# A four-layer graph network: turns of the matrix by row tiles, zeros in PE's waits, and graph 3's last state turned back in two parts

## The diff under test

The wake has 7 matmuls on zeros in place of 10; 6 more stand ahead of the square and 4 ahead of graph 0's first hop. The turn of the matrix is done by row tiles of the result, each in a bank of its own and with its own high and low copy, tile 1 first. The square and its rest come ahead of graph 0's turn. For graph 3 the state of the last step is not formed: `kept` is turned back, and added to `x1` in place with -0.25, then `lifted` is turned back, and added with 0.5. Graph 3's row maxima and their biases are taken for each half of the columns by itself. The lists of turns and the banks are reordered elsewhere too.

```diff
-WAKES = 10
+WAKES = 7
+KEEP = {'power0': 6, 'hop0_a': 4}
...
 VECTOR
-    stats0:0 adj_lo norm0:0 stats0:1 adj_t_lo h0_lo:0 norm0:1 bias_lo stats0:2 stats0:3 power0_lo h0_lo:1 norm0:2
+    adj_t_lo:0.1 stats0:0 adj_lo adj_t_lo:0.0 norm0:0 stats0:1 h0_lo:0 power0_lo norm0:1 stats0:2 bias_lo stats0:3
...
-    variance:2 kept:3.4 lift:3.4 state:3.4 inv_t0:1 shift:2 values_t0:1 x2:3 inv_t1:1 stats2:3 values_t1:1
+    variance:2 kept:3.4 lift:3.4 shift:2 inv_t0:1 x1_kept:3 values_t0:1 inv_t1:1 x2:3 values_t1:1 stats2:3
...
-    scores_t1:3 peak:3 nbias:3 norm3_dve:2 inv_t0:3 values_t0:3 inv_t1:3 values_t1:3 result:1 h3_lo:2 x3:3 stats3:3
+    scores_t1:3 peak_t0:3 nbias_t0:3 peak_t1:3 nbias_t1:3 norm3_dve:2 inv_t0:3 values_t0:3 inv_t1:3 values_t1:3
 SCALAR
-    adj_hi adj_t_hi h0_hi:0 h0_turned:0 bias_hi power0_hi power0_copy h0_turned:1 hops0_a h0_hi:1 hops0_b h0_hi:2
-    h0_hi:3 h0_turned:2 power1_hi gate_hi hops0:1 hops0:2 h1_hi:0 state0:0 state_hi:0.0 m_hi:0.0 h1_hi:1 h0_turned:3
+    adj_hi adj_t_hi:0.1 adj_t_hi:0.0 h0_hi:0 power0_hi power0_copy h0_turned:0 bias_hi h0_hi:1 h0_turned:1 hops0_a
+    hops0_b hops0:1 h0_turned:2 h0_hi:2 warm gate_hi h0_hi:3 hops0:2 power1_hi h1_hi:0 state0:0 state_hi:0.0
...
 TENSOR
-    wake@0 turn_adj@3 turn0:0@0 power0@5 power0_rest hop0_a@3 turn0:1@2 hop0_a_low out0:0@0 power1@6 out0:1@3
-    hop0_b@5 hop0:1@7 turn0:2@4 out0_hops:0 hop0_low:1 hop0:2@2 hop0_low:2 out0_hops:1 out0:2@4 turn1:0@5
+    wake@0 turn_adj:0.1@3 turn_adj:0.0@7 power0@2 power0_rest turn0:0@5 hop0_a@3 hop0_a_low power1@5 hop0_b@4
+    turn0:1@6 hop0:1@2 out0:0@1 hop0_low:1 out0_hops:0 turn0:2@4 out0:1@6 out0_hops:1 hop0:2@0 hop0_low:2 turn0:3@1
...
-    w5:3.4@5 w34:3.4 u5:3.4 var:2@4 turn3:0@7 row:2@1 hop3:0@2 back:3@4 hop3_low:0 hop3_c:0@5 attend_t0:1@7
+    w4_low:3.4 column:2@0 w5:3.4@4 w34:3.4 u5:3.4 var:2@1 hop3:0@3 back_kept:3@7 row:2@0 back:3@5 turn3:0@2
...
 POOL
-    pick var_eps0:0 rstd0:0 var_eps0:1 rstd0:1 cheb0 var_eps0:2 var_eps0:3 rstd0:2 rstd0:3 gate_sums var_eps1:0
+    var_eps0:0 rstd0:0 pick var_eps0:1 rstd0:1 cheb0 var_eps0:2 rstd0:2 var_eps0:3 rstd0:3 gate_sums var_eps1:0
...
+                def x1_kept(g, k):
+                    dve.wait_ge(back_kept_sum, at("back_kept", g))
+                    dve.scalar_tensor_tensor(x1[g], bank("back_kept", g)[:, 0:N], -0.25, x1[g], ALU.mult, ALU.add).then_inc(x1_kept_set, 1)
+
                 def x2_step(g, k):
                     dve.wait_ge(back_sum, at("back", g))
+                    if ("x1_kept", g, 0) in count:
+                        dve.wait_ge(x1_kept_set, at("x1_kept", g))
                     dve.scalar_tensor_tensor(x2[g], bank("back", g)[:, 0:N], 0.5, x1[g], ALU.mult, ALU.add).then_inc(x2_set, 1)
...
+                def peak_half(t):
+                    def step(g, k):
+                        dve.wait_ge(scores_set[t], at(f"scores_t{t}", g))
+                        dve.scalar_tensor_tensor(peak[g][:, t:t + 1], top[g][:, t:t + 1], LEAK, top[g][:, t:t + 1], ALU.mult, ALU.max).then_inc(peak_half_set[t], 1)
...
                 def adj_t_high(g, k):
-                    act.wait_ge(adj_t_sum, 1)
-                    act.activation(adj_tr_hi, bank("turn_adj").rearrange("p (t n) -> p t n", t=NT), ACT.Copy).then_inc(adj_t_hi_set, 1)
+                    act.wait_ge(adj_t_sum, at("turn_adj", 0, k))
+                    act.activation(adj_tr_hi[:, k, :], bank("turn_adj", 0, k)[:, 0:N], ACT.Copy).then_inc(adj_t_hi_set, 1)
...
+                def on_zeros(out, times):
+                    zeros = nc.const_aps.tensor(0.0, (P, P), F32)
+                    for _ in range(times):
+                        pe.matmul(out[:, 0:P], zeros, zeros, start=True, stop=False, skip_group_check=True)
+
                 def turn_adj(g, k):
-                    out = take("turn_adj", 0, 0, adj_t_lo_set, 1)
+                    out = take("turn_adj", 0, k, adj_t_lo_set, at("adj_t_lo", 0, k))
                     pe.wait_ge(ident_set, 1)
                     for t in range(NT):
                         pe.wait_ge(adj_landed[t], 16)
-                        for r in range(NT):
-                            last = pe.transpose(out[:, r * N + t * P:r * N + (t + 1) * P], adj_nat[:, t, r * P:(r + 1) * P], ident[:])
+                        last = pe.transpose(tiles(out, t), adj_nat[:, t, k * P:(k + 1) * P], ident[:])
                     last.then_inc(adj_t_sum, 1)
 
                 def power0(g, k):
                     out = take("power0", 0, 0, adj2_set, 1)
+                    on_zeros(out, KEEP["power0"])
                     pe.wait_ge(adj_hi_set, NT)
-                    pe.wait_ge(adj_t_hi_set, 1)
+                    pe.wait_ge(adj_t_hi_set, NT)
                     node_product(out, adj_tr_hi, adj_nat_hi, True)
...
                 def hop0_a(g, k):
                     out = take("hop0_a", g, k, hops0_a_set, at("hops0_a", g))
+                    on_zeros(out, KEEP["hop0_a"] if g == 0 else 0)
...
+                def back_kept(g, k):
+                    out = take("back_kept", g, k, x1_kept_set, at("x1_kept", g))
+                    pe.wait_ge(kept_set, at("kept", g, STEPS - 1))
+                    turn(out, kept[g], back_kept_sum)
+
                 def back(g, k):
                     out = take("back", g, k, x2_set, at("x2", g))
-                    state_ready(pe, g, STEPS)
-                    turn(out, state[g], back_sum)
+                    if ("back_kept", g, 0) in count:
+                        pe.wait_ge(lifted_set, at("lift", g, STEPS - 1))
+                        turn(out, lifted[g], back_sum)
+                    else:
+                        state_ready(pe, g, STEPS)
+                        turn(out, state[g], back_sum)
```

More of the change, by code:

```diff
@@ L46 @@
 VECTOR = """
-    stats0:0 adj_lo norm0:0 stats0:1 adj_t_lo h0_lo:0 norm0:1 bias_lo stats0:2 stats0:3 power0_lo h0_lo:1 norm0:2
[L48 to L60, removed]
-    stats3:0 var_eps3:0 shift:1 m_lo:3.4 scores_t0:1 scores_t1:1 rh:3.4 spread:2 peak:1 square:2 nbias:1 h3_lo:0
@@ new lines @@
+    h0_lo:1 norm0:2 norm0:3 x1:0 stats1:0 h0_lo:2 x1:1 h0_lo:3 stats1:1 norm1:0 gate_lo ht_lo:0.0 norm1:1 x1:2
+    stats1:2 m_lo:0.0 power1_lo ht_lo:1.0 rh:0.0 norm1:2 kept:0.0 lift:0.0 state:0.0 ht_lo:2.0 m_lo:1.0 ht_lo:0.1
+    rh:1.0 m_lo:2.0 m_lo:0.1 kept:1.0 lift:1.0 rh:0.1 state:1.0 rh:2.0 kept:0.1 lift:0.1 state:0.1 ht_lo:1.1
+    kept:2.0 lift:2.0 x1:3 ht_lo:0.2 state:2.0 stats1:3 m_lo:1.1 m_lo:0.2 ht_lo:2.1 norm1:3 rh:0.2 rh:1.1 ht_lo:3.0
+    m_lo:2.1 kept:1.1 kept:0.2 lift:0.2 state:0.2 rh:2.1 lift:1.1 m_lo:3.0 state:1.1 ht_lo:0.3 kept:2.1 rh:3.0
@@ new lines @@
+    m_lo:0.3 lift:2.1 ht_lo:1.2 state:2.1 rh:0.3 kept:3.0 m_lo:1.2 kept:0.3 ht_lo:2.2 lift:0.3 state:0.3 lift:3.0
+    rh:1.2 m_lo:2.2 state:3.0 ht_lo:0.4 kept:1.2 rh:2.2 lift:1.2 m_lo:0.4 ht_lo:3.1 state:1.2 kept:2.2 lift:2.2
+    rh:0.4 state:2.2 m_lo:3.1 ht_lo:1.3 kept:0.4 lift:0.4 ht_lo:2.3 state:0.4 rh:3.1 m_lo:1.3 kept:3.1 x2:0 stats2:0
+    m_lo:2.3 var_eps2:0 lift:3.1 rh:1.3 state:3.1 rh:2.3 kept:1.3 lift:1.3 ht_lo:3.2 state:1.3 kept:2.3 lift:2.3
+    m_lo:3.2 state:2.3 ht_lo:1.4 spread:0 square:0 rh:3.2 variance:0 m_lo:1.4 ht_lo:2.4 shift:0 kept:3.2 lift:3.2
@@ new lines @@
+    state:3.2 rh:1.4 scores_t0:0 scores_t1:0 m_lo:2.4 kept:1.4 ht_lo:3.3 lift:1.4 peak:0 state:1.4 rh:2.4 m_lo:3.3
+    x2:1 nbias:0 stats2:1 kept:2.4 var_eps2:1 lift:2.4 state:2.4 inv_t0:0 rh:3.3 values_t0:0 x2:2 inv_t1:0 stats2:2
+    values_t1:0 var_eps2:2 power2_lo kept:3.3 lift:3.3 state:3.3 spread:1 square:1 x3:0 variance:1 ht_lo:3.4
+    stats3:0 var_eps3:0 shift:1 m_lo:3.4 scores_t0:1 scores_t1:1 rh:3.4 spread:2 peak:1 square:2 nbias:1 h3_lo:0
+    variance:2 kept:3.4 lift:3.4 shift:2 inv_t0:1 x1_kept:3 values_t0:1 inv_t1:1 x2:3 values_t1:1 stats2:3
@@ L67 @@
+    scores_t0:2 var_eps2:3 scores_t1:2 peak:2 x3:1 nbias:2 norm2_dve:3 stats3:1 var_eps3:1 inv_t0:2 values_t0:2
+    result:0 inv_t1:2 spread:3 square:3 values_t1:2 variance:3 h3_lo:1 shift:3 x3:2 stats3:2 scores_t0:3 var_eps3:2
+    scores_t1:3 peak_t0:3 nbias_t0:3 peak_t1:3 nbias_t1:3 norm3_dve:2 inv_t0:3 values_t0:3 inv_t1:3 values_t1:3
+    h3_lo:2 x3:3 stats3:3 var_eps3:3 result:1 norm3_dve:3 h3_lo:3 result:2 result:3
 """
 SCALAR = """
-    adj_hi adj_t_hi h0_hi:0 h0_turned:0 bias_hi power0_hi power0_copy h0_turned:1 hops0_a h0_hi:1 hops0_b h0_hi:2
@@ new lines @@
+    h0_turned:3 m_hi:0.0 h1_hi:1 state0:1 r_gate:0.0 state_hi:1.0 hops0:3 z_gate:0.0 cand:0.0 h1_hi:2 m_hi:1.0
+    state0:2 state_hi:0.1 state_hi:2.0 ht_hi:0.1 r_gate:1.0 m_hi:2.0 m_hi:0.1 z_gate:1.0 cand:1.0 r_gate:0.1
+    r_gate:2.0 z_gate:0.1 cand:0.1 ht_hi:1.1 state_hi:1.1 z_gate:2.0 cand:2.0 ht_hi:0.2 state_hi:0.2 m_hi:1.1
+    m_hi:0.2 ht_hi:2.1 r_gate:1.1 r_gate:0.2 state_hi:2.1 h1_hi:3 m_hi:2.1 z_gate:1.1 z_gate:0.2 cand:0.2 state0:3
+    state_hi:3.0 r_gate:2.1 cand:1.1 m_hi:3.0 ht_hi:0.3 z_gate:2.1 state_hi:0.3 r_gate:3.0 cand:2.1 m_hi:0.3
@@ new lines @@
```

(92 more changed lines are left out.)

28 lines of the change are left out of this document (3 added, 25 removed).

## What the kernel has to compute

```python
h = maximum(layernorm(x), 0); x = x + relu([h, A^T h, 2 A^T A^T h - h, A^T h, 2 A^T A^T h - h] @ Theta1 + bias)   # layer 0
h = maximum(layernorm(x), 0)                                                                   # layer 1, five steps
for _ in range(5):
    m = adj @ h
    z = sigmoid([m, m] @ w3.T + w3_b + h @ u3.T + u3_b)
    r = sigmoid([m, m] @ w4.T + w4_b + h @ u3.T + u3_b)
    hv = tanh([m, m] @ w5.T + w5_b + (r * h) @ u5.T + u5_b)
    h = (1 - z) * h + z * hv
x = x + h
h = maximum(layernorm(x), 0)                                                                   # layer 2
e = (h @ a_i)[:, :, None] + (h @ a_j)[:, None, :]
e = (e - mean(e)) * rsqrt(var(e) + 1e-14) * adj + adj
x = x + sigmoid(einsum('bij,bjd->bid', softmax(leaky_relu(e, 0.2), axis=1), h))
h = maximum(layernorm(x), 0)                                                                   # layer 3
x = x + [h, A h, A A h, A A A h, A h, A A h, A A A h] @ weight_1
```

## Where the time went without the edit

| | |
|---|---|
| time, median of 3 runs | 117.08 us (117.02 to 117.2) |
| profiled execution, time | 116.51 us |
| profiled execution, span of the slowest core | 114.7 us (all cores 112.1 to 114.7) |
| PE busy | 107.3 us (94%) |
| VectorE (DVE) busy | 88.5 us (77%) |
| ScalarE (ACT) busy | 78.4 us (68%) |
| GpSimd (POOL) busy | 47.2 us (41%) |
| chain that ended last | PE 80%, issue 8%, POOL 4%, DVE 4%, ACT 2% |

### One profiled run, no edit

The page is one execution under the profiler, slowest core; times in us unless marked ns, Lnnn a source line. Parts: engine busy times, 40 slices in busy tenths (PEclk is TensorE's granted clock), DMA queues, the critical chain, the costliest instruction groups (busy, mean ns, idle before and its releaser), DMA issues.

```text
span 114.7 us, 2511 instructions; the slowest of 8 cores (112.1 to 114.7 us)
## 1 busy us (share of the span) xinstructions
PE 107.3 (94%) x790; PEld 101.2 (88%) x790; DVE 88.5 (77%) x258; ACT 78.4 (68%) x213; POOL 47.2 (41%) x88
## 2 busy tenths in 40 slices
...
DMA packets 2361, 3.09 MB, mean 27 GB/s; under 512 B 523, under 2 KB 1836, under 8 KB 2348
## 3 DMA queue, kind: packets, MB, share of 16 engines
...
...
## 4 chain that ended last, share of the span: by engine, by line
PE 80%; issue 8%; POOL 4%; DVE 4%; ACT 2%; POOLq 0%; DVEq 0%
PE psum L775 15%; PE psum L788 9%; PE psum L793 8%; PE psum L798 8%; PE psum L961 8%; PE psum L794 7%; PE psum L782 7%; PE psum L768 7%; PE psum L808 3%; PE psum L1005 2%; PE psum L981 2%; POOL rstd L358 1%; DVE y L449 1%; PE psum L989 1%; PE psum L978 1%
## 5 line engine op out<-in xcount | busy, mean ns | idle before, releaser
L373 POOL TENSOR_TENSOR state_lo<-state,state_hi 128x256 fp32r<-128x256 f32 x20 | 15.3, 763 | 29.7 <-ACT state_hi L661 29.7
L793 PE MATMUL psum<-m_hi,gate_hi 128*128 128x256 f32 x60 | 18.6, 310 | 0.0
L358 POOL TENSOR_TENSOR rstd<-var_eps,minus_half 128x2 f32<-128x2 f32 x16 | 11.8, 737 | 13.5 <-DVE var_eps L442 13.0
L798 PE MATMUL psum<-m_lo,gate_hi 128*128 128x256 f32 x60 | 17.0, 287 | 0.0
L794 PE MATMUL psum<-m_hi,gate_lo 128*128 128x256 f32 x60 | 16.8, 280 | 0.0
L434 DVE BATCH_NORM_STATS2 moments_of<-x 128x6 f32<-128x256 f32 x16 | 6.8, 432 | 7.1 <-DMA x<-x 6.8
L674 ACT ACTIVATE r_gate<-psum,gate_b 128x256 f32<-128x256 f32 x20 | 9.4, 475 | 4.3 <-PE psum L798 4.0
L961 PE MATMUL psum<-rh,gate_u 128*128 128x256 f32 x40 | 12.0, 382 | 0.2 <-DVE rh L483 0.2
L501 DVE SCALAR_TENSOR_TENSOR state<-kept,lifted 128x256 f32<-128x256 f32 x20 | 11.5, 575 | 0.3
L775 PE MATMUL psum<-both_tr_hi,ht_hi 128*128 128x256 f32 x40 | 11.6, 313 | 0.0
L798 PEld LDWEIGHTS psum<-m_lo,gate_hi 128*128 128x128 f32 x60 | 11.3, 189 | 0.4 <-DVE m_lo L399 0.4
...
## 6 DMA issues: line engine op xcount, KB each, us to landing
...
```

Of the source, the lines that this page charges most:

```text
L358: pool.tensor_tensor(rstd[layer][g], var_eps[layer][g], minus_half[:], ALU.pow).then_inc(rstd_set[layer], 1)
L373: pool.tensor_tensor(state_lo[g], state[g], state_hi[g].bitcast(F32), ALU.subtract).then_inc(state_lo_set, 1)
L793: pe.matmul(out, gate_hi[:, which, :], v_hi, start=start, stop=False, skip_group_check=True)
L798: return pe.matmul(out, gate_hi[:, which, :], v_lo, start=False, stop=False, skip_group_check=True)
```

## Forecast, written ahead of the run

PE was taken to bound the kernel from 9.28 us on. Gains of 1.8 (clock), 0.9 (early square) and 0.3 (tail), less 0.9 (zeros), 0.3 (waits) and 0.22 (turns), net about 1.6: 115.4 us, range 114.2 to 116.5.

## Measured

The kernel now needs 1.5% less time.

The changed kernel takes 115.35 us (115.29 to 115.41, four runs) against 117.13 us (117.02 to 117.2) before: a ratio of 0.9849, 95% interval 0.9811 to 0.9887. The two profiled executions stand nearer to each other: 116.51 us before (span 114.7) and 115.41 us after (span 113.6).

What follows compares the result with a forecast made beforehand.

Steps and rivals of the forecast that it cites:

- PE sets the end from 9.28 us on: Whole kernel: PE is busy in nearly every row from 9.28 us to the last matmul at 112.06 us.
- The full clock comes at about 9 us instead of 12.9, worth 1.8 us: Head: zeros fill most of PE's gap, so about 3.6 us of work at half rate becomes 1.8.
- Of the square 0.9 us is done early, against 0.9 us of zeros ahead of the first hop and 0.3 us of new waits: Head: 0.9 of the square's 1.3 us precedes 9.28; against it, zeros up to 0.9 and copy waits about 0.3.
- The extra turn for graph 3 costs 0.22 us, the shorter chain and the halved row maxima give back 0.3 us: Graph 3's extra pair of turns costs 0.22 us; in the tail, 0.3 of PE's 0.67 us idle may come back.
- The way to the other side: small waits in the steady stretch that eat 2 us: Steady stretch: reordered turns put waits between matmuls, 2 us over a hundred; then 117.5 us. Chance of slower: 0.09.

## Looking back

### Why the prediction was right in the whole, and off in its terms

The main cause of the 1.8 us: the head of the changed kernel fills PE's wait for graph 0's norm with zeros and with the square of the matrix, and this brings two gains, both ended by 26 us, when ScalarE starts the first candidate state of layer 1. Timed again, the whole change gave 1.3 us (ratio 0.9886 against 0.9849).

The first gain is the order. The new order alone, without any of its new zeros, took 0.54% less time than the kernel before, 0.6 us; and by the ratios to the kernel before, the changed kernel is 0.8 to 1.2%, 1.0 to 1.4 us, ahead of the old order with its clock held by zeros. In the traces it is 0.5 to 1.0 us: at a full clock the changed kernel's first candidate starts 17.1 to 17.2 us after VectorE's statistics of graph 1's input (17.4 on one core), and the old order's 17.7 to 17.8; with graph 0's turn put back ahead of the square and all else kept, 18.0 to 18.1. Besides the square, one turn on VectorE belongs to it: in the old list the low part of the turned matrix waited behind the statistics of graph 1's input, and the new list has it in front.

The second gain is the clock. Ten zero matmuls in the old order, with the clock held, took 0.33% off, 0.4 us, with an interval from 0.8 us to nothing; in the new order the zeros are worth 0.6 to 1.0%, 0.7 to 1.1 us. In 39 runs of the kernel before, the slowest core had a mean granted clock of 0.97 in 29 and of 0.985 in 10, never 1.00; the changed kernel's slowest core had 0.997 or more each time. The 29 took 117.1 us on average and the 10 took 116.1, though a late input may have its share in that. The price of half rate, at equal arrival of graph 0's input, was 1.02 us in one pair of cores in the new order without zeros, 1.46 us in another with graph 0's turn put back, and up to 0.45 us in the old order. So neither half gives the whole: each alone brought 0.4 to 0.6 us of the 1.3 to 1.8, and how the rest divides depends on which is added first.

Point by point:

- *PE sets the end from 9.28 us on.* In the kernel before the chain that ended last does run over matmuls from 9.28 us on, and after the first candidate it and the changed kernel both take 85.0 to 85.2 us on every core. It does not carry over to the changed head: there the chain has no matmul before 11.67 us, and the landing of graph 0's input and the copies of the square lead.
- *The full clock comes at about 9 us instead of 12.9, worth 1.8 us.* The mechanism was right: the clock is 1.00 from 10.4 to 11.6 us, where it was 0.50, and the full rate came even before 9 us, since the square's first four products, at 7.11 us, span 0.72 us. The term was too large: 0.4 to 1.1 us in place of 1.8. In the profiled pair it was hardly 0.15 us: the old kernel at half rate took 20.14 us from graph 0's input to the candidate, and with ten zeros ahead of graph 0's turn, at the full clock, 19.99 us. The forecast priced every slow matmul in full; here a second chain, over the norms of the other graphs, was nearly as long. In the kernel before the chain that ended last runs over matmuls from 9.28 us on; with the clock held by zeros it has no matmul before 20.32 us, and runs over GpSimd's and VectorE's steps.
- *Of the square 0.9 us is done early, against 0.9 us of zeros ahead of the first hop and 0.3 us of new waits.* I let the first two cancel, which leaves a net loss of 0.3 us; measured, the order gives 0.6 to 1.4 us net. The eight zero passes span 1.06 us, from 9.32 us on, but the products of the first hop do not lie on the chain that ended last, which goes through the square's copies to VectorE's low part, ended at 11.62 us. Here the zeros fill a wait and cost next to nothing: without them the cores at the full spacing took 19.1 to 19.3 us from graph 0's input to the candidate, with them 19.3 to 19.4 (19.6 on one).
- *The extra turn for graph 3 costs 0.22 us, the shorter chain and the halved row maxima give back 0.3 us.* The net was near zero, as forecast: 22.16 us from last candidate to last sum against 22.13. With graph 3's last state formed whole again in the new lists it is 22.51 us, so it pays back 0.35 us that the new lists otherwise lose. What in them loses it stays open.
- *The way to the other side: small waits in the steady stretch that eat 2 us.* From the first to the last candidate the kernel before takes 62.98 us and the changed one 62.97 us on their slowest cores. Nothing was lost there.

So 115.4 us was met by errors that cancel, which is luck: the clock 0.7 to 1.4 us too high, the order with its zeros and waits 0.9 to 1.7 us too low. Part of the rest is luck of arrival: the profiled executions differ by 1.12 us at the first candidate, of which 0.34 us is an input that was in use earlier (6.50 against 6.84 us).

The Trainium skill, "TensorE: Matmul & The Clock Gate", Part 1, says that the half rate is the array's default state and that activity releases it. The traces agree: with zeros in the wait the products of the square lie 0.12 us apart, where they were 0.21.
